# A bias add moved on GpSimd and a layer norm moved from VectorE to ScalarE in a three-part decoder layer on one Trainium2 core

## Chip, cores and metric

The kernel runs on one core of a Trainium2 chip. The metric is the device time in microseconds (us) of one execution; lower is better. The engines are called by their short names: PE (TensorE), DVE (VectorE), ACT (ScalarE), POOL (GpSimd), SP (the queue that issues most transfers).

## What is computed

For each of 4 batches of 512 tokens with 256 features (all in float32), three blocks follow one another, each added to its input and normalised without learned weights:

```python
x = _layernorm(x + _L0_attn_ref(x, ...), axis=-1)      # x1: gated recurrence over tokens
x = _layernorm(x + _L0_xattn_ref(x, ctx_1024, ...), axis=-1)   # x2: 16-head cross attention
x = _layernorm(x + _L0_ffn_ref(x, ...), axis=-1)       # x3: token-mixing feed-forward

def _layernorm(x, axis=-1, eps=1e-05):
    m = jnp.mean(x, axis=axis, keepdims=True)
    v = jnp.var(x, axis=axis, keepdims=True)
    return (x - m) / jnp.sqrt(v + eps)
```

The cross attention ends in `out @ W_o + b_o`. The bias `b_o` (256 numbers, `xbo` in the kernel, spread over all partitions) is the one that this change moves.

## The kernel before

**Stages.** After a prologue the kernel runs six steps `s` (stages). In stage `s` five batches are under way, one in each role: `r = s + 2` (recurrence), `o = s + 1` (gated output and x1), `b = s` (attention), `f = s - 1` (x2 and feed-forward), `e = s - 2` (the last norm). Numbers outside 0 to 3 mean that the role is empty. So in stage 1 batch 3 is in the recurrence, batch 2 gets its x1, batch 1 is in attention and batch 0 in feed-forward; in stage 2 there is no recurrence any more, and in stage 3 no x1.

**Slots and quarters.** Each stage has 16 slots `n` of 4 quarters `i`, written (n, i). Each engine has its own program, a loop over stages, slots and quarters that calls small functions of the roles (`projecting`, `gated_end`, `feed_forward`, `last_norm`, ...), which compare `at` with the quarter at which their piece belongs. These constants, written by hand, set the order on each engine; semaphores tie the engines. An engine works through its own list in order, so whatever waits holds all that is behind it.

**The loop of a quarter.** PE makes a score tile (L746, bank 5 or 6) and ACT its exponential into `PT` (L1294); a score tile needs the bank, so the exponential of two quarters before. PE makes tiles for the row maxima (L737), and DVE reduces each to one column of `MX` (L1725). These tiles rotate over two PSUM banks, in some quarters over more (`max_banks`). One slot behind, PE sums values (`PT` x `Vs`, L760) into bank 7. Every fourth slot ACT unloads bank 7 into `OT` (L1301), and DVE and ACT invert the denominators (`den`, L1745, L1324, L1326). At some places PE runs filler matmuls (L988 and L995) before a tile of maxima.

**The recurrence (stages 0 and 1).** Per element `e` of 16: POOL's product `W<-kT,W` (L2042), DVE's scan `W<-bank,W` (L1623), POOL's multiply `W<-qT,W` (L2053), which needs that scan; PE reduces four multiplies at a time (L717).

**What the change touches.** `x1b` holds x1 of two batches, in turn. When PE has transposed it (`gt1`), POOL adds the bias to it (L2116 for batch 0 in the prologue, L2075 for the others, in stage `o - 1` at (7,0)). In the next stage, at (3,0) and (3,2), DVE adds the attention's output (L1662; it waits for the bias add), takes the statistics (L1596, L1602), POOL makes the inverse deviation `rs[1]` (L2020, L2022, at (4,0)), and DVE normalises two tiles of 128 x 256 each at (4,1) and at (4,2) into `x2` (L1609, which also stands for the other norms: `x1b<-xtok` for x1 and `rl<-xr` for the last one). PE transposes `x2` at (5,3) and (6,0), ACT copies it (L1242), DVE mixes neighbouring tokens (`xk` L1676, then `xr` and `xk` L1683, two instructions each), and PE projects the result (L699 `fwr,xr`) from (8,0) on. For x1, ACT copies the two transposed halves into `x1T` (L1205), from which PE makes queries (L677 `x1T,xwq`). POOL's small steps `MP`/`MR` (L2087 to L2093) prepare the maxima for PE. The last batch's x2 has code of its own in the tail.

Of the kernel before, what the change touches and what calls it, by code (L numbers as in the profile page):

```python
# [5 lines left out]
ALU = mybir.AluOpType  # L6
# [5 lines left out]
P = 128  # L12
# [231 lines left out]
def count(per, b, n):  # L244


    return b * per + (n + FIRST)


def build(nc, t):  # L250
    ctx = ExitStack()
    with ctx:
# [5 lines left out]
        def sem(name, before=0):  # L258

            counting.append((ctx.enter_context(nc.semaphore(name)), FIRST + before))  # L260
            return counting[-1][0]
# [112 lines left out]
        Q_in = [sem(f"Q_in{g}") for g in range(NG)]  # L374
        m_step = sem("m_step", 3); m_parts = sem("m_parts", 1); m_in = sem("m_in")
        pv_done = sem("pv_done"); d_sh = sem("d_sh"); d_ln = sem("d_ln"); d_inv = sem("d_inv"); normal = sem("normal"); dense = [sem(f"dense{g}") for g in range(NG)]
        x2_done = sem("x2_done"); mix_p = sem("mix_p"); mix_done = sem("mix_done")
        r_abs = sem("r_abs"); r_exp = sem("r_exp"); r_ln = sem("r_ln"); r_ls = sem("r_ls"); r_sig = sem("r_sig")
        ka2 = sem("ka2"); f_mul = sem("f_mul"); x3_done = sem("x3_done"); o_out = sem("o_out")
# [6 lines left out]

        kT1, qT1 = xr[:, 0, :], xr[:, 1, :]
        nb = sb("nb", [P, NT])
        vh = rl[:, :, :].rearrange("p (j t) n -> p j (t n)", j=2)
        pick = PT[:, 0, 0:2, :].rearrange("p a (e n) -> p (a e) n", n=P)  # L390
        out_v = t["out"].rearrange("b (t p) d -> b p t d", p=P)
# [697 lines left out]
        def _(act):  # L1089
# [145 lines left out]
                    act.activation(parts[:, 1, :, :], full32[:, :, :], ACT.Copy).then_inc(Q_mid, 1)  # L1235

            def feed_forward(f, at):
                if at in ((6, 0), (6, 1)):
                    m = at[1]
                    act.wait_ge(*full_of(f"t{m}", f))  # L1240
                    act.wait_ge(mix_done, count(2, f, 0))
                    act.activation(x2T[:, m, 1:S + 1], bank(f"t{m}")[:, :], ACT.Copy).then_inc(emptied(f"t{m}"), 1)  # L1242
                if at in ((8, 1), (8, 3)):
                    m = at[1] // 2
                    act.wait_ge(*full_of(f"r{m}", f))
                    act.wait_ge(o_out, count(16, f, 0))
                    act.activation(rl[:, 2 * m:2 * m + 2, :], tokens(f"r{m}"), ACT.Copy).then_inc(emptied(f"r{m}"), 1)
                if at == (9, 0) and f == 0:
                    act.wait_ge(*read("r1", f))
                    act.wait_ge(x3_done, count(NT, f, 0))  # L1250
                    act.activation(ra[:, :, :], rl[:, :, :], ACT.Abs).then_inc(r_abs, 1)
                if at == (9, 3):
                    act.wait_ge(r_abs, count(1, f, 1))
                    act.activation(ra[:, :, :], ra[:, :, :], ACT.Exp, scale=1.0 if f else -1.0).then_inc(r_exp, 1)
                if at == (10, 2):
                    act.wait_ge(r_exp, count(1, f, 1))
                    act.activation(ra[:, :, :], ra[:, :, :], ACT.Ln, bias=one[:, :]).then_inc(r_ln, 1)
                if at in ((9, 1), (10, 1)) and f < LAST - 1:
                    m = at[0] - 9
                    act.wait_ge(*full_of(f"f{m}", f))  # L1260
                    act.wait_ge(*full_of("w1", f - 1))
                    act.activation(ka[:, m, :], bank(f"f{m}")[:, :], ACT.Relu).then_inc(emptied(f"f{m}"), 1)
                    if f == 0:
                        act.wait_ge(*read(f"f{m}", f))
                        act.activation(ka[:, m, :], ka[:, m, :], ACT.Square).then_inc(ka2, 1)
                if at == (11, 1):
                    act.wait_ge(r_ls, count(1, f, 1))
                    act.activation(ra[:, :, :], ra[:, :, :], ACT.Exp).then_inc(r_sig, 1)
# [282 lines left out]
        def _(dve):  # L1551
# [104 lines left out]
            def feed_forward(f, at):  # L1656
# [7 lines left out]
                if at in ((3, 1), (3, 3)):  # L1664
                    dve.wait_ge(*read(f"y{at[1] // 2}", f))
                    statistics(1, xb, f, at[1] // 2)
                if at in ((4, 1), (4, 2)):
                    dve.wait_ge(*full_of("t1", f - 1))
                    dve.wait_ge(x3_done, count(NT, f, 0))
                    norm(1, xb, x2, x2_done, f, ((0, 1), (2, 3))[at[1] - 1])  # L1670
# [331 lines left out]
        def _(pool):  # L2002
# [15 lines left out]
            def inverse_deviation(n, b):  # L2018
# [2 lines left out]
                pool.wait_ge(ve_done[n], count(1, b, 1))  # L2021
                pool.tensor_tensor(rs[n][:, :], rs[n][:, :], mhalf[:, :], ALU.pow).then_inc(rs_done[n], 1)  # L2022

            def normalise(b, g):
                pool.wait_ge(d_inv, count(NG, b, g + 1))
                pool.tensor_tensor(OT[:, g, :], OT[:, g, :], den[:, :], ALU.mult).then_inc(normal, 1)  # L2026
# [28 lines left out]
            def gated_end(o, at):  # L2055
                if at == (0, 3) and o > 1:
                    pool.wait_ge(z_sig, count(1, o, 1))
                    pool.tensor_tensor(kz[:, 1:3, :], kz[:, 1:3, :], ab[:, 1:3, :], ALU.mult).then_inc(gate_z, 1)
                if at == (1, 3):
                    pool.wait_ge(o_sq, count(1, o, 1))  # L2060
                    pool.wait_ge(gate_z, count(1, o, 1))
                    pool.tensor_tensor(oS[:, :, :], oS[:, :, :], kz[:, 1:3, :], ALU.mult).then_inc(o_gate, 1)
                if at == (2, 3):
                    pool.wait_ge(o_rs, count(1, o, 1))
                    pool.wait_ge(o_gate, count(1, o, 1))
                    pool.tensor_tensor(oS[:, :, :], oS[:, :, :], rsd.unsqueeze(1).broadcast_to([P, ND, S]),
                                       ALU.mult).then_inc(gated, 1)
                if at == (3, 2) and o > 1:
                    second_rest(K_mid, K_lo, o)
                if at == (5, 2):  # L2070
                    inverse_deviation(0, o)
                if at == (7, 0):
                    pool.wait_ge(w2_in, W2_ALL)
                    pool.wait_ge(*full_of("gt1", o))
                    pool.tensor_tensor(x1b[:, o % 2, :, :], x1b[:, o % 2, :, :], xbo[:, :].unsqueeze(1).broadcast_to([P, NT, D]),  # L2075
                                       ALU.add).then_inc(x1b_done, 1)

            def feed_forward(f, at):
                if at == (4, 0):
                    inverse_deviation(1, f)  # L2080
            def max_parts(b, g):

                pool.wait_ge(*read(f"m{4 * g + 3}.{NT - 2}", b))
# [18 lines left out]
            def prologue():  # L2102
# [6 lines left out]
                for e in range(DV):  # L2109
# [1 line left out]
                    second_product(e + 5)  # L2111
                pool.wait_ge(z_sig, count(1, 1, 1))
                pool.tensor_tensor(kz[:, 1:3, :], kz[:, 1:3, :], ab[:, 1:3, :], ALU.mult).then_inc(gate_z, 1)
                pool.wait_ge(w2_in, W2_ALL)
                pool.wait_ge(*full_of("gt1", 0))
                pool.tensor_tensor(x1b[:, 0, :, :], x1b[:, 0, :, :], xbo[:, :].unsqueeze(1).broadcast_to([P, NT, D]),  # L2116
                                   ALU.add).then_inc(x1b_done, 1)

            prologue()
            for s in STEPS:  # L2120
# [3 lines left out]
                for n in range(H):  # L2124
                    for i in range(NT):
# [9 lines left out]
                            feed_forward(f, (n, i))  # L2135
                        if f is not None and 0 < f < LAST:
                            squared(f, (n, i))
                        if o is not None:
                            gated_end(o, (n, i))
                        if r is not None:  # L2140
# [57 lines left out]
```

## Time and profile before

| | |
|---|---|
| median of 3 runs | 486.86 us |
| lowest and highest | 485.07 and 487.38 us |
| the profiled execution | 488.39 us |
| its span, first to last instruction | 486.4 us |
| granted TensorE clock, mean | 0.988 |
| busy: PE / DVE / ACT / POOL | 443.1 / 377.9 / 285.8 / 227.8 us |

The profile is of one execution. Busy time says how full an engine is, not whether anybody waits for it; for that the chain of work that ended last, and the timelines with the idle time in brackets, are read. Stage 0 runs from about 92 us, stage 1 from 191, stage 2 from 295, stage 3 from 386, and the tail from 458 us.

### The profile page before, as it was taken

What the parts mean: (1) busy time and instruction counts of PE and PEld (TensorE: products, weight loads), DVE (VectorE), ACT (ScalarE), POOL (GpSimd) and SP (SyncE); (2) the same over time, 40 slices, a digit from 0 to 9 for tenths busy, and PEclk for the clock granted to TensorE, in tenths of its full rate; (3) what the DMA queues carried; (4) which work ended last, traced back from release to release, by engine and by line L of the source; (5) the groups of instructions that cost most, each with busy time, mean ns of one, the idle gap of its engine ahead of it and who ended that gap; (6) DMA issues with size and microseconds to landing.
All of it is one profiled execution on the core that took longest, in us unless ns stands there. A gap on an engine that the chain in (4) does not pass through costs nothing.

```text
span 486.4 us, 6336 instructions
## 1 busy us (share of the span) xinstructions
PE 443.1 (91%) x1958; PEld 187.7 (39%) x1958; DVE 377.9 (78%) x640; ACT 285.8 (59%) x512; POOL 227.8 (47%) x226
## 2 busy tenths in 40 slices
PE   8999999999989899999989999998989988899994
PEld 3433543234332224353442324443433432334563
DVE  1798998967789876587998898599858589854475
ACT  3334463454577656654877766546686644777543
POOL 5477988651279983531589874424022011020100
PEclk8999999999999989999999999999999999999998
DMA  6736746244955404128924204220243310000101
GB/s 206 275 102 167 186 126 199 69 128 113 239 127 152 119 14 132 44 66 211 213 55 125 73 1 119 78 77 3 65 109 77 79 54 2 2 0 2 43 2 43
DMA packets 26512, 47.33 MB, mean 97 GB/s; under 512 B 5456, under 2 KB 16368, under 8 KB 26480
## 3 DMA queue, kind: packets, MB, share of 16 engines
q1 hardware_dynamic: 24512, 44.05, 34.2%
q10 hardware_dynamic: 1968, 2.88, 2.3%
q8 instruction: 16, 0.26, 0.2%
q14 instruction: 16, 0.13, 0.1%
HBM read 35.19 MB, written 9.96 MB: 93 GB/s over the span
## 4 chain that ended last, share of the span: by engine, by line
PE 56%; DVE 24%; ACT 8%; issue 6%; POOL 2%; DMA 2%; ACTq 1%; SPq 1%; DVEq 0%; POOLq 0%
PE bank L677 15%; PE bank L699 11%; DVE MX L1725 11%; PE bank L760 7%; PE bank L746 6%; PE bank L737 5%; ACT PT L1294 4%; PE bank L850 3%; PE bank L717 2%; DVE W L1623 2%; DVE st L1596 1%; DMA xT<-in_xT 1%; PE bank L979 1%; PE bank L988 1%; DVE den L1745 1%
## 5 line engine op out<-in xcount | busy, mean ns | idle before, releaser
L1725 DVE TENSOR_REDUCE MX<-bank 128x1 f32<-128x512 f32 x256 | 166.0, 681 | 63.7 <-PE bank L737 61.0
L1294 ACT ACTIVATE PT<-bank 128x512 f32<-128x512 f32 x256 | 144.5, 597 | 85.0 <-PE bank L746 80.2
L737 PE MATMUL bank<-KS,QS 96*128 96x512 bf16 x240 | 87.9, 384 | 17.8 <-DVE MX L1725 16.7
L746 PE MATMUL bank<-QS,KS 99*128 99x512 bf16 x256 | 94.2, 384 | 8.4 <-ACT PT L1294 7.3
L2053 POOL TENSOR_TENSOR W<-qT,W 128x512 f32<-128x512 f32 x48 | 63.2, 1320 | 23.0 <-DVE W L1623 10.1
L760 PE MATMUL bank<-PT,Vs 128*32 128x512 f32 x512 | 69.1, 611 | 2.7 <-ACT PT L1294 2.7
L746 PEld LDWEIGHTS bank<-QS,KS 99*128 99x128 bf16 x256 | 24.0, 97 | 95.4 <-issue 56.7
L737 PEld LDWEIGHTS bank<-KS,QS 96*128 96x128 bf16 x240 | 23.4, 98 | 64.5 <-DVE MX L1725 40.2
L2042 POOL TENSOR_TENSOR W<-kT,W 128x512 f32<-128x512 f32 x32 | 41.5, 1298 | 6.7 <-ACT kT L1142 6.7
L1623 DVE TENSOR_TENSOR_SCAN W<-bank,W 128x512 f32<-128x512 f32 x32 | 38.8, 1213 | 0.3 <-ACT bank L1157 0.3
L1868 DVE TENSOR_TENSOR_SCAN W<-bank,W 128x512 f32<-128x512 f32 x32 | 37.9, 1208 | 0.2 <-POOL W L2100 0.2
L2087 POOL TENSOR_TENSOR MP<-MX,zero 128x16 bf16<-128x16 f32 x15 | 3.6, 242 | 53.3 <-issue 34.0
L2053 POOL TENSOR_TENSOR W<-xr,W 128x512 f32<-128x512 f32 x16 | 21.2, 1331 | 8.3 <-DVE W L1868 8.3
L2020 POOL TENSOR_TENSOR rs<-mv,eps 128x4 f32<-128x4 f32 x9 | 1.8, 202 | 47.6 <-DVE mv L1602 47.6
L760 PEld LDWEIGHTS bank<-PT,Vs 128*32 128x32 f32 x512 | 10.3, 108 | 27.7 <-issue 23.8
L2026 POOL TENSOR_TENSOR OT<-OT,den 128x512 f32<-128x512 f32 x9 | 12.2, 1361 | 17.8 <-ACT den L1326 17.8
L2100 POOL TENSOR_TENSOR W<-xr,W 128x512 f32<-128x512 f32 x16 | 20.2, 1272 | 0.1
L2033 POOL TENSOR_TENSOR ka<-ka 128x512 f32<-128x512 f32 x4 | 4.2, 1039 | 30.9 <-DVE ka L1696 19.1
L717 PE MATMUL bank<-W,hsel 128*32 128x512 f32 x128 | 17.0, 605 | 0.8 <-POOL W L2053 0.7
L988 PE MATMUL bank<-identb 128*128 128x512 bf16 x62 | 17.7, 380 | 0.1
L699 PE MATMUL bank<-wo,oS 128*128 128x256 f32 x64 | 15.1, 381 | 0.4 <-DVE oS L1892 0.4
L699 PE MATMUL bank<-fwr,xr 128*128 128x256 f32 x64 | 15.2, 381 | 0.1
(233 smaller groups left out, 732.8 us busy)
## 6 DMA issues: line engine op xcount, KB each, us to landing
W<-v_rows SPq DMA_DIRECT2D x20, 512.0 KB, 9.9
k_parts<-parts SPq DMA_DIRECT2D x24, 128.0 KB, 2.3
KS<-k_parts SPq DMA_DIRECT2D x16, 192.0 KB, 3.5
q_parts<-parts SPq DMA_DIRECT2D x24, 128.0 KB, 2.3
QS<-q_parts SPq DMA_DIRECT2D x16, 192.0 KB, 3.5
cT<-in_cT SPq DMA_DIRECT2D x4, 512.0 KB, 4.6
xtok<-in_x SPq DMA_DIRECT2D x4, 512.0 KB, 6.6
W<-v_rows ACTq DMA_DIRECT2D x4, 512.0 KB, 5.9
```

Of the source, the lines that this page charges most:

```text
L677: ins = pe.matmul(out, w_of(k), x_of(k), start=(k == 0), stop=(k == ND - 1))
L699: ins = pe.matmul(bank(name, b)[:, half * D:(half + 1) * D], x[:, k, tt * P:(tt + 1) * P], w[:, k, :], start=(k == 0), stop=(k == tiles - 1))
L717: ins = pe.matmul(bank(f"o{g}", a)[32 * j:32 * j + 32, :], hsel[:, i, :], W[:, 4 * q + j, :], start=(i == 0), stop=(i == 1))
L737: pe.matmul(bank(n, b)[:, :], QS[0:NS, h, i * P:(i + 1) * P], KS[0:NS, h, :], start=True, stop=True).then_inc(filled(n, b), 1)
L746: pe.matmul(bank(name, b)[:, :], KS[0:NR, h, kt * P:(kt + 1) * P], QS[0:NR, h, :], start=True, stop=True).then_inc(filled(name, b), 1)
L760: ins = pe.matmul(bank(f"pv{g}")[32 * j:32 * j + 32, :], Vs[:, kt, 4 * g + j, :], PT[:, n % 2, j, :], start=(kt == 0), stop=(kt == NT - 1))
L1294: act.activation(PT[:, n % 2, j, :], bank(name, b)[:, :], ACT.Exp).then_inc(emptied(name, b), 1)
L1623: dve.tensor_tensor_scan(W[:, e, :], bank("decay", r)[:, :], W[:, e, :], 0.0, ALU.mult, ALU.add).then_inc(s_done, 1)
L1725: dve.tensor_reduce(MX[:, NT * h + i:NT * h + i + 1], bank(n, b)[:, :], AX.X, ALU.max).then_inc(emptied(n, b), 1)
L1868: dve.tensor_tensor_scan(W[:, e, :], bank("decay", r)[:, :], W[:, e, :], 0.0, ALU.mult, ALU.add).then_inc(s_done, 1)
L2042: pool.tensor_tensor(W[:, e, :], kT[:, :], W[:, e, :], ALU.mult).then_inc(u_pool, 1)
L2053: pool.tensor_tensor(W[:, e, :], qT1 if r == 1 else qT[:, :], W[:, e, :], ALU.mult).then_inc(p_done, 1)
```

## The change

It moves POOL's bias add of every batch. Batch 0's goes from the end of the prologue into stage 0, (4,1); those of batches 1 and 2 go from (7,0) of the stage before to (2,0) of the stage in which the batch is in attention; batch 3's goes from (7,0) of stage 2 to (12,0) of stage 3. And it moves the norm of x2 of batches 1 and 2 (in stages 2 and 3) from DVE at (4,1) and (4,2) to ACT at (4,3) and (5,0), as `Identity` with a scale and a bias per token; the bias, minus mean times inverse deviation, comes from two small new steps of POOL. Batch 0's x2 stays on DVE.

```diff
 @@ scalar engine @@
             def feed_forward(f, at):
+                if at in ((4, 3), (5, 0)) and f:
+                    half = at[0] - 4
+                    act.wait_ge(nb1_set, count(1, f - 1, 1))
+                    act.wait_ge(*full_of("t1", f - 1))
+                    act.wait_ge(x3_done, count(NT, f, 0))
+                    for tt in (2 * half, 2 * half + 1):
+                        act.activation(x2[:, tt, :], x1b[:, f % 2, tt, :], ACT.Identity, bias=nb1[:, tt:tt + 1],
+                                       scale=rs[1][:, tt:tt + 1]).then_inc(x2_done, 1)
...
-                if at in ((4, 1), (4, 2)):
+                if at in ((4, 1), (4, 2)) and f == 0:
                     dve.wait_ge(*full_of("t1", f - 1))
                     dve.wait_ge(x3_done, count(NT, f, 0))
                     norm(1, xb, x2, x2_done, f, ((0, 1), (2, 3))[at[1] - 1])
...
+            def negative_mean(f):
+
+                pool.wait_ge(rs_done[1], count(1, f, 1))
+                pool.wait_ge(x2_done, count(NT, f, 0))
+                pool.tensor_tensor(nb1[:, :], mv[1][:, :, 0], rs[1][:, :], ALU.mult).then_inc(nb1_mul, 1)
+                pool.wait_ge(nb1_mul, count(1, f - 1, 1))
+                pool.tensor_tensor(nb1[:, :], zero[:, 0:NT], nb1[:, :], ALU.subtract).then_inc(nb1_set, 1)
...
-                if at == (7, 0):
+
+            def attending(b, at):
+                if at == ((4, 1), (2, 0), (2, 0), (12, 0))[b]:
                     pool.wait_ge(w2_in, W2_ALL)
-                    pool.wait_ge(*full_of("gt1", o))
-                    pool.tensor_tensor(x1b[:, o % 2, :, :], x1b[:, o % 2, :, :], xbo[:, :].unsqueeze(1).broadcast_to([P, NT, D]),
+                    pool.wait_ge(*full_of("gt1", b))
+                    pool.tensor_tensor(x1b[:, b % 2, :, :], x1b[:, b % 2, :, :], xbo[:, :].unsqueeze(1).broadcast_to([P, NT, D]),
                                        ALU.add).then_inc(x1b_done, 1)

             def feed_forward(f, at):
                 if at == (4, 0):
                     inverse_deviation(1, f)
+                    if f:
+                        negative_mean(f)
...
-                pool.wait_ge(w2_in, W2_ALL)
-                pool.wait_ge(*full_of("gt1", 0))
-                pool.tensor_tensor(x1b[:, 0, :, :], x1b[:, 0, :, :], xbo[:, :].unsqueeze(1).broadcast_to([P, NT, D]),
-                                   ALU.add).then_inc(x1b_done, 1)
...
+                        if b is not None:
+                            attending(b, (n, i))
```

POOL in stage 1 around (7,0), before: products of the recurrence (L2042), a normalisation of `OT`, and the bias add (L2075) between two products.

```order
L2042 TENSOR_TENSOR W<-kT,W 128x512
L2026 TENSOR_TENSOR OT<-OT,den 128x512
L2042 TENSOR_TENSOR W<-kT,W 128x512
L2075 TENSOR_TENSOR x1b<-x1b,xbo 128x1024
L2042 TENSOR_TENSOR W<-kT,W 128x512
L2053 TENSOR_TENSOR W<-qT,W 128x512
L2042 TENSOR_TENSOR W<-kT,W 128x512
```

The same place of POOL with the change (the line numbers are those of the changed file).

```order
L2060 TENSOR_TENSOR W<-kT,W 128x512
L2044 TENSOR_TENSOR OT<-OT,den 128x512
L2060 TENSOR_TENSOR W<-kT,W 128x512 x2
L2071 TENSOR_TENSOR W<-qT,W 128x512
L2060 TENSOR_TENSOR W<-kT,W 128x512
```

The bias add is gone, and the third product follows the second directly.

POOL in stage 2 around (2,0), before: the four small steps of the maxima, then the gated product `oS`.

```order
L2087 TENSOR_TENSOR MP<-MX,zero 128x16
L2088 TENSOR_TENSOR MR<-MX,MP 128x16
L2089 TENSOR_TENSOR MP<-MR,zero 128x16
L2093 TENSOR_TENSOR MP<-MR,MP 128x16
L2066 TENSOR_TENSOR oS<-oS,ab 128x1024
```

The same place with the change.

```order
L2109 TENSOR_TENSOR MP<-MX,zero 128x16
L2110 TENSOR_TENSOR MR<-MX,MP 128x16
L2111 TENSOR_TENSOR MP<-MR,zero 128x16
L2115 TENSOR_TENSOR MP<-MR,MP 128x16
L2095 TENSOR_TENSOR x1b<-x1b,xbo 128x1024
L2084 TENSOR_TENSOR oS<-oS,ab 128x1024
```

The bias add of batch 2 now stands right behind the fourth small step. Stage 1 has the same rows there.

ACT in stage 2 from (3,1) to (5,3), before: exponentials (`PT`) and the unloading of a value bank (`OT`).

```order
L1221 ACTIVATE parts<-full 128x1024
L1294 ACTIVATE PT<-bank 128x512 x7
L1301 ACTIVATE OT<-bank 128x512
L1294 ACTIVATE PT<-bank 128x512 x4
L1273 ACTIVATE mrow<-bank 48x128
```

The same place of ACT with the change (`x` is the tile `x2`, `nb` is `nb1`).

```order
L1223 ACTIVATE parts<-full 128x1024
L1304 ACTIVATE PT<-bank 128x512 x6
L1246 ACTIVATE x<-x1b,nb,rs 128x256 x2
L1304 ACTIVATE PT<-bank 128x512
L1311 ACTIVATE OT<-bank 128x512
L1246 ACTIVATE x<-x1b,nb,rs 128x256 x2
L1304 ACTIVATE PT<-bank 128x512 x4
L1283 ACTIVATE mrow<-bank 48x128
```

One pair of norm activations stands ahead of exponential (4,3), the other between the unloading and exponential (5,0).

## Rows read from the trace of the kernel before

**Rows 1.** The page, part 4: shares by engine of the chain that ended last.

```profile
PE 56%; DVE 24%; ACT 8%; issue 6%; POOL 2%; DMA 2%; ACTq 1%; SPq 1%; DVEq 0%; POOLq 0%
```

**Rows 2.** Timeline, POOL, stage 0: start us, us, instruction, idle before it and releaser.

```profile
125.42 0.22 POOL L2087 TENSOR_TENSOR MP<-MX,zero 128x16 bf16<-128x16 f32 x1 [13.55 <-DVE MX L1725]
...
139.68 2.35 POOL L2075 TENSOR_TENSOR x1b<-x1b,xbo 128x1024 f32<-128x1024 f32 x1
...
151.02 1.26 POOL L2053 TENSOR_TENSOR W<-qT,W 128x512 f32<-128x512 f32 x1 [0.40 <-DVE W L1623]
```

**Rows 3.** Timeline, POOL, stage 1.

```profile
205.29 2.36 POOL L2066 TENSOR_TENSOR oS<-oS,ab 128x1024 f32<-128x1024 f32 x1 [2.57 <-ACT ab L1199]
...
240.24 2.80 POOL L2075 TENSOR_TENSOR x1b<-x1b,xbo 128x1024 f32<-128x1024 f32 x1
...
245.92 1.71 POOL L2042 TENSOR_TENSOR W<-kT,W 128x512 f32<-128x512 f32 x1
249.93 1.27 POOL L2053 TENSOR_TENSOR W<-qT,W 128x512 f32<-128x512 f32 x1 [2.29 <-DVE W L1623]
```

**Rows 4.** Timeline, DVE, stage 1 (the first row without POOL beside it).

```profile
211.04 1.22 DVE L1566 TENSOR_TENSOR full<-full,parts 128x1024 f32<-128x1024 f32 x1
...
241.95 1.21 DVE L1623 TENSOR_TENSOR_SCAN W<-bank,W 128x512 f32<-128x512 f32 x1
...
243.66 2.85 DVE L1683 SCALAR_TENSOR_TENSOR xk<-xk,muk,x2T 128x512 f32<-128x512 f32 x2
246.43 2.28 DVE L1566 TENSOR_TENSOR full<-full,parts 128x1024 f32<-128x1024 f32 x1
```

**Rows 5.** Timeline, PE, stage 1: the max tile behind DVE's stretch.

```profile
252.20 0.39 PE L737 MATMUL bank<-KS,QS 96*128 96x512 bf16 x1 [1.07 <-DVE MX L1725]
```

**Rows 6.** Timelines of DVE, POOL, DVE and PE, stages 0 and 2.

```profile
132.55 1.33 DVE L1609 TENSOR_SCALAR x1b<-xtok,mv,rs 128x256 f32<-128x256 f32 x1
...
338.84 2.81 POOL L2075 TENSOR_TENSOR x1b<-x1b,xbo 128x1024 f32<-128x1024 f32 x1
...
339.36 2.85 DVE L1683 SCALAR_TENSOR_TENSOR xr<-xk,mur,x2T 128x512 f32<-128x512 f32 x1
...
344.70 1.89 PE L699 MATMUL bank<-fwr,xr 128*128 128x256 f32 x8
```

**Rows 7.** Timelines of DVE, POOL and PE, stage 2 around (2,0).

```profile
308.11 1.37 DVE L1609 TENSOR_SCALAR rl<-xr,mv,rs 128x256 f32<-128x256 f32 x4
309.40 0.69 DVE L1725 TENSOR_REDUCE MX<-bank 128x1 f32<-128x512 f32 x1
...
308.67 0.24 POOL L2093 TENSOR_TENSOR MP<-MR,MP 128x16 bf16<-128x16 f32 x1
...
311.01 0.60 PE L737 MATMUL bank<-KS,QS 96*128 96x512 bf16 x2
```

**Rows 8.** Timelines of ACT, PE and DVE: a norm on ACT, and stage 2.

```profile
61.13 2.08 ACT L1488 ACTIVATE x1b<-xtok,nb,rs 128x256 f32<-128x256 f32 x4 [0.25 <-DVE nb L1945]
...
327.69 0.61 ACT L1301 ACTIVATE OT<-bank 128x512 f32<-128x512 f32 x1
...
338.03 0.62 ACT L1205 ACTIVATE x1T<-bank 128x512 f32<-128x512 f32 x1
...
328.35 1.25 PE L988 MATMUL bank<-identb 128*128 128x512 bf16 x5
...
334.84 0.39 PE L737 MATMUL bank<-KS,QS 96*128 96x512 bf16 x1 [1.48 <-DVE MX L1725]
...
339.08 1.88 PE L677 MATMUL bank<-x1T,xwq 128*128 128x512 f32 x4
...
326.39 0.73 DVE L1609 TENSOR_SCALAR x<-x1b,mv,rs 128x256 f32<-128x256 f32 x2
```

**Rows 9.** Timeline, ACT, stage 3 from exponential (4,2) on.

```profile
409.10 1.08 ACT L1294 ACTIVATE PT<-bank 128x512 f32<-128x512 f32 x2 [2.59 <-PE bank L746]
...
414.07 0.63 ACT L1324 ACTIVATE den<-den 128x512 f32<-128x512 f32 x1
```

More of the change, by code:

```diff
@@ L376, in build @@
         pv_done = sem("pv_done"); d_sh = sem("d_sh"); d_ln = sem("d_ln"); d_inv = sem("d_inv"); normal = sem("normal"); dense = [sem(f"dense{g}") for g in range(NG)]
+        nb1_mul = sem("nb1_mul"); nb1_set = sem("nb1_set")
         x2_done = sem("x2_done"); mix_p = sem("mix_p"); mix_done = sem("mix_done")
@@ L388, in build @@
         nb = sb("nb", [P, NT])
+        nb1 = sb("nb1", [P, NT])
         vh = rl[:, :, :].rearrange("p (j t) n -> p j (t n)", j=2)
```

## The prediction

> **What bounds the kernel now.** I read the chain that ended last first: it changes engines all the time, mostly PE, then DVE, with POOL at 2% [rows 1]. No engine is the bound throughout, so every moved operation has to be judged where it stands. I then went along the chain and the timelines of the stretches that the change touches. In them a stage is a loop of four engines: PE makes a score tile, ACT takes its exponential, PE makes a tile of maxima, DVE reduces it. DVE and POOL are further tied by one thing that the timeline shows. A TENSOR_SCALAR of DVE, of which two alone take 0.73 us [rows 8], lasts 1.33 us while a POOL product runs, and the second instruction of the mix, issued at 339.36, ends at 342.21, 0.56 us after the bias add that runs from 338.84 to 341.65 [rows 6]. The one that stands behind waits for the other's end. Reductions and scans that read a PSUM bank show none of this: the scan at 241.95 keeps its 1.21 us beside POOL's work [rows 4].
>
> **The bias add, taken away.** Four adds of 128x1024 on POOL, 2.35 us free of DVE and 2.80 beside it [rows 2, 3].
> Prologue end: POOL next needs maxima of DVE, long after; 0.
> Stage 0, at (7,0): the add at 139.68 goes, but the multiply of 151.02 starts when a scan of DVE ends, after 0.40 us of idleness [rows 2]. POOL's lead ends there, DVE was not waiting for it: 0, at most 0.4.
> Stage 1: the add at 240.24 goes. The next product takes its place; the multiply of the first scan needs that scan's end, 241.95 + 1.21 = 243.16 [rows 4], and starts at 243.24 (POOL starts 0.08 us after a scan, as at 249.93 [rows 3], where the scan ended at 249.85). It keeps the first mix instruction of DVE (queued at 243.66) out until 244.5, the next product the second one until about 246.2; the pair ends near 246.75, where it ended at 246.51, so +0.25. But then POOL waits for the second scan, and the subtraction behind the pair, which took 2.28 us beside POOL's product of 245.92 to 247.63, takes its free time of 1.22 [rows 3, 4]: -1.06. Together DVE is 0.8 us early, and PE's tile at 252.20, which waited 1.07 us for DVE [rows 5], moves by as much: **-0.8**. It could be 0 (if the scans stay) or -1.9 (if the pair too loses its waits).
> Stage 2: without the add at 338.84 the second mix instruction ends near 340 instead of 342.21. But PE starts its first product with that result at 344.70 without waiting [rows 6]: 0. Cover lost, it would be -2.
>
> **The bias add, put back.** Stage 0 at (4,1): it lands in front of 13.55 us of idleness [rows 2], beside reductions only; 0.
> Stage 1 at (2,0): behind the four small steps of the maxima, in a hole of 2.57 us before the gated product [rows 3]; 2.35 fits; 0.
> Stage 2 at (2,0): the same place, but DVE here has the last norm of batch 0, four TENSOR_SCALAR from 308.11 on, 0.32 us apart, the fourth at 309.07. POOL's last small step starts at 308.67, 0.24 us long, so the add is queued at 308.85, during the third [rows 7]. The fourth comes behind it and waits for 309.1 + 2.35 = 311.45; it ends near 311.6 instead of 309.48. The reduction behind it (309.40) is 2.1 us late and frees its bank at 312.2; the second of PE's two max tiles of 311.01, issued 0.22 us later, needs that bank (two rotate here): 312.2 - 311.23 = **+1.0**. POOL's gated product starts 0.1 us late, which its reader, eight quarters on, does not see. Bounds: 0, if the fourth slips in first, to 2.1.
> The Trainium skill, page "SBUF — State Buffer", section "Who interferes with whom", says that the port pair that VectorE and GpSimd share is an exclusive lock: the one that issued first has it for its whole instruction and the other is fully blocked. By a shared bandwidth instead, the fourth instruction would be stretched by some tenths, and this term would be near 0. The trace agrees with the lock (342.21 against 341.65).
> Stage 3 at (12,0): nothing waits for the add before the tail, and DVE's instruction there is queued ahead of it; 0.
>
> **Norm of x2 on ACT.** Removed from DVE: two pairs per stage, 0.73 us a pair [rows 8]. Added to ACT: four activations of 128x256 took 2.08 us, so 0.5 each, 1.0 a pair [rows 8]. The added negated mean, two POOL steps of about 0.3 us behind the deviation, is ready over 2 us before ACT needs it in stage 2 and 0.8 before in stage 3; hidden.
> Where they stand matters: both pairs come after exponential (4,2), the second one behind the unloading of a value bank. Queued behind them are exponentials (4,3) and (5,0), and the unloading.
> Stage 2: the unloading (327.69) moves by 1.0, and with it PE's filler at 328.35, which starts as the unloading ends [rows 8]. All of PE is 1.0 late until its wait of 1.48 us for DVE at 334.84 takes it up; DVE is itself 0.65 early there, since its second pair stood on the chain. But ACT is packed from its next row copy to the second x1T copy, which ends at 338.03 + 0.62 = 338.65; PE projects from it at 339.08 [rows 8]. Slack 0.4 against 1.0 late: **+0.65**. The relief of DVE is lost behind it. Bounds: -0.65 (ACT catches up) and +2.0 (both pairs paid).
> Stage 3: the same insertion behind 409.10: exponential (4,3) 410.6, unloading 411.1, second pair 411.5, exponentials (5,0), (5,1), (5,2) at 412.5, 413.0, 413.6 (the last waits for PE's score), so the logarithm of the denominators stands at 414.1; it stood at 414.07 and waited for DVE [rows 9]. DVE gains up to 1.3 us, ACT loses them: **0**, with bounds -1.3 and +2.0. The x2 tiles are ready before PE's transposes in both stages.
>
> **Sum**: -0.8 + 1.0 + 0.65 + 0 = +0.85 us. The profiled execution took 488.39 us (span 486.4), so it would take 489.2; it is 1.5 us above the median 486.86 of the three runs shown, and against the median the forecast is 487.7. I call changes of over 0.5% (2.4 us) measurable here, since the runs before already lie 0.5% apart.
>
> **Rivals.**
> (a) DVE's relief counts. If ACT's delay finds slack, DVE's 0.65 and 1.3 come through beside stage 1's 0.8, and the add does not collide at (2,0): 486.86 - 2.75 = 484.1. For it: DVE is the second engine of the chain [rows 1]. Against: ACT has 0.4 us of slack at the x1T copies. Chance 0.17, with its neighbours (stage 1's whole -1.9) down to 483.
> The Trainium skill, page "Perfetto Trace Analysis", section "Optimizing Scalar/DVE Operations", says that offloading to ScalarE may make sense if DVE is saturated. By that rule the time would be this rival's. The trace does not bear it out well: PE waits for DVE at some tiles only (1.48 us at 334.84), and DVE waits for PE at others.
> (b) Slower: ACT becomes the bound. Each pair stands in front of an exponential that PE's next score but one needs. If PE cannot use its waits for DVE, stages 2 and 3 pay 2.0 each: -0.8 + 1.0 + 4.0 = +4.2, 491.1. It decides once the path from (4,3) to (6,3) has under 0.5 us of slack in both stages. Against: PE waits 1.48 us for DVE in that stretch of stage 2 [rows 8]. Chance 0.15.
> (c) The add does not collide: everything as forecast, but the (2,0) term 0: 486.7. It needs POOL's small steps to come 0.3 us later against DVE's norm; both hang on the same reduction, so their distance should hold. Chance 0.15.
> (d) POOL's chain in stages 0 and 1 gives back all 2.35 and 2.80: 481.7. For it: POOL has its 2% of the chain [rows 1], and its products are closely packed there. Against: the wait at 151.02. Chance 0.03.
> The forecast: 0.5, its own range 486.3 to 489.0.
>
> **How the numbers follow.** Low 483.9 takes in the point of (a), and high 490.2 a collision at its upper bound of 2.1 with one of (b)'s two stages in part; outside lie (d) with (a)'s far end (0.07) and (b)'s core (0.12). Faster: (a) in most of its width and (d), 0.18. Slower: (b), and a collision of 2.1 with it, 0.15. Same: the rest, 0.67.
>
> **What would show it.** In the profile after: stage 1's subtraction near 1.22 us and the tile wait at 252 shorter; in stage 2 one TENSOR_SCALAR of the last norm over 2 us long and PE's max tile waiting 1 us for DVE; the mix instructions of stage 2 free of the 2.85; ACT's pairs at 1.0 each and the filler of stage 2 a microsecond later against its tile; ACT, not DVE, ahead of the denominators in stage 3. I am wrong if the fourth instruction keeps 0.40, if PE waits for ACT at (5,1) to (5,3) longer than before, or if stage 1 keeps its length.

## The result: no clear change, on the slow side

| | before | after |
|---|---|---|
| median, 22 runs each | 486.94 us | 488.64 us |
| lowest and highest | 484.79 and 488.55 | 485.69 and 488.99 |
| ratio after / before | | 1.0031 (95%: 1.0019 to 1.0043) |
| the profiled execution / its span | 488.39 / 486.4 us | 487.53 / 485.6 us |
| busy PE / DVE / ACT / POOL | 443.1 / 377.9 / 285.8 / 227.8 | 443.0 / 374.8 / 289.6 / 228.3 |

By these medians the change costs 1.7 us. The interval does not reach 1, and the size stays within the 0.5% below which I call a change not measurable here. When the same two kernels were timed again later, beside the experiments, the ratio was 1.0024 (1.0010 to 1.0037) and the median after 487.47. The runs of either kernel fall into three groups, and how many fall into each moves a median more than the change does:

| group medians (runs) | shortest | middle | longest |
|---|---|---|---|
| before, 110 runs in all | 485.05 (31) | 486.99 (66) | 488.40 (13) |
| after, 34 runs in all | 485.87 (2) | 487.42 (16) | 488.87 (16) |

Group against group, the change costs 0.8, 0.4 and 0.5 us. The mean granted clock goes with the groups: 0.995 to 0.998, 0.991 to 0.993 and 0.988 to 0.989 in the kernel before, and 0.996 to 0.997, 0.991 to 0.995 and 0.988 to 0.991 in the changed one. These are stretches of the kernel before and then of the changed one (columns: stretch, its length, busy PE, PEld, DVE, ACT, POOL, then the granted clock, DMA share, GB/s):

```profile
5.00:10.00 5.00, 3.72 (x10) 1.79 (x9) 1.64 (x6) 1.44 (x2) 4.04 (x1) 0.75 0.65 204
10.00:15.00 5.00, 5.00 (x11) 2.09 (x11) 0.69 (x1) 3.63 (x6) 3.89 (x3) 0.91 1.01 345
170.00:175.00 5.00, 4.33 (x13) 0.77 (x13) 4.01 (x7) 1.77 (x4) 4.73 (x4) 0.66 0.26 44
```

```profile
5.00:10.00 5.00, 4.24 (x14) 1.74 (x12) 1.64 (x6) 1.58 (x3) 3.56 (x1) 1.00 0.51 148
10.00:15.00 5.00, 5.00 (x13) 2.26 (x12) 1.48 (x3) 3.38 (x6) 4.38 (x3) 1.00 0.98 336
170.00:175.00 5.00, 5.00 (x18) 1.17 (x16) 3.05 (x5) 1.48 (x4) 3.42 (x5) 0.66 0.00 2
```

Both executions have part of 170 to 175 at the lower level (1.2 instead of 2.4 GHz). The kernel before has a second such dip between 5 and 15, where the two programs run the same instructions. That is why the changed kernel's own execution is shorter than the one it is compared with: it is 1.57 us ahead at the first value group, which stands in stage 0, and I take these out below. Of the 22 runs of the first comparison 13 of after and 3 of before are in the longest group.

**Where the time went.** PE sums values in 64 groups of eight matmuls (`bank<-PT,Vs`), one per slot of stages 0 to 3. Their start times in two traces, subtracted, show each microsecond where it arises; between two such places the difference stands still to 0.02 us, but for single groups.

The chain that ended last answers to [rows 1]: DVE's share is down from 24% to 18%, ACT's up from 8% to 12%.

```profile
PE 57%; DVE 18%; ACT 12%; issue 7%; POOL 2%; ACTq 1%; DMA 1%; SPq 0%; DVEq 0%; POOLq 0%
```

*Stage 1.* VectorE's timeline after, the place of [rows 4]; then GpSimd's, the place of [rows 3]; then PE's tile of maxima of [rows 5] (columns: start, length, engine, line, operation and tiles, and idle time before with its releaser):

```profile
242.05 3.08 DVE L1693 SCALAR_TENSOR_TENSOR xk<-xk,muk,x2T 128x512 f32<-128x512 f32 x2
245.05 1.21 DVE L1576 TENSOR_TENSOR full<-full,parts 128x1024 f32<-128x1024 f32 x1
246.19 1.21 DVE L1633 TENSOR_TENSOR_SCAN W<-bank,W 128x512 f32<-128x512 f32 x1
...
242.85 1.72 POOL L2060 TENSOR_TENSOR W<-kT,W 128x512 f32<-128x512 f32 x1
247.47 1.27 POOL L2071 TENSOR_TENSOR W<-qT,W 128x512 f32<-128x512 f32 x1 [2.90 <-DVE W L1633]
...
249.75 0.39 PE L739 MATMUL bank<-KS,QS 96*128 96x512 bf16 x1 [0.22 <-DVE MX L1735]
```

The mix pair takes 3.08 instead of 2.85, the subtraction 1.21 instead of 2.28 (2.28 beside POOL's product, which now comes only after 2.90 us of idleness). PE waits 0.22 instead of 1.07. From there on all is **0.84 us earlier**.

*Stage 2, (2,0).* VectorE, GpSimd and PE after, the place of [rows 7]:

```profile
305.66 3.42 DVE L1619 TENSOR_SCALAR rl<-xr,mv,rs 128x256 f32<-128x256 f32 x4
309.00 1.87 DVE L1735 TENSOR_REDUCE MX<-bank 128x1 f32<-128x512 f32 x3
...
306.21 0.24 POOL L2115 TENSOR_TENSOR MP<-MR,MP 128x16 bf16<-128x16 f32 x1
306.42 2.50 POOL L2095 TENSOR_TENSOR x1b<-x1b,xbo 128x1024 f32<-128x1024 f32 x1
...
309.73 0.39 PE L739 MATMUL bank<-KS,QS 96*128 96x512 bf16 x1 [0.79 <-DVE MX L1735]
```

The four norm instructions take 3.42 us instead of 1.37, the maximum behind them is late, and PE waits for it: **0.96 us later**.

*Stage 2, ScalarE.* ScalarE's timeline after, the place of [rows 8] up to the `x1T` copy, then PE's filler and projection:

```profile
325.73 1.08 ACT L1246 ACTIVATE x<-x1b,nb,rs 128x256 f32<-128x256 f32 x2
326.71 0.58 ACT L1304 ACTIVATE PT<-bank 128x512 f32<-128x512 f32 x1
327.19 0.59 ACT L1311 ACTIVATE OT<-bank 128x512 f32<-128x512 f32 x1
327.66 1.09 ACT L1246 ACTIVATE x<-x1b,nb,rs 128x256 f32<-128x256 f32 x2
...
337.33 0.61 ACT L1207 ACTIVATE x1T<-bank 128x512 f32<-128x512 f32 x1
...
327.83 1.25 PE L990 MATMUL bank<-identb 128*128 128x512 bf16 x5
338.04 1.95 PE L679 MATMUL bank<-x1T,xwq 128*128 128x512 f32 x4
```

Against a shift of -1.49 ahead of this place (where all of the above adds up), the second `x1T` copy is at -0.70, so ScalarE arrives 0.8 us late, and the projection that stood at 339.08 is 0.45 us late; it now starts 0.10 us after the copy's end where it had 0.43. The value groups behind stand **0.52 us later**.

*Stage 3.* VectorE's last step and ScalarE ahead of the logarithm of the denominators (the last row; [rows 9] has it before), after, and then before:

```profile
411.70 0.73 DVE L1755 STREAM_SHUFFLE den<-OT 128x512 f32<-128x512 f32 x1
411.74 1.67 ACT L1304 ACTIVATE PT<-bank 128x512 f32<-128x512 f32 x3
413.31 0.62 ACT L1334 ACTIVATE den<-den 128x512 f32<-128x512 f32 x1
```

```profile
413.29 0.74 DVE L1745 STREAM_SHUFFLE den<-OT 128x512 f32<-128x512 f32 x1
413.38 0.60 ACT L1294 ACTIVATE PT<-bank 128x512 f32<-128x512 f32 x1 [1.72 <-PE bank L746]
```

The logarithm is 0.76 us ahead of 414.07, the same 0.76 as everywhere in the stage: **0**. But the 0 is a balance. Before, the logarithm came 0.04 us behind VectorE's end at 414.03, with ScalarE idle for 0.1 us. After, VectorE ends at 412.43, 0.88 us ahead of the logarithm, and what the logarithm follows is ScalarE's own row of three exponentials, without a gap. VectorE's gain is there, and ScalarE's load takes up whatever it could have given.

*What was not foreseen.* At the end of stage 2 (groups at 378 and 383) another 0.30 us is lost. PE waits there for a small transfer that ScalarE issues. The issue and the waiting score, after, and then before:

```profile
377.06 0.72 ACTq L1285 DMA_DIRECT2D QS<-mrow  x1
379.64 0.39 PE L748 MATMUL bank<-QS,KS 99*128 99x512 bf16 x1 [0.20 <-DMA QS<-mrow]
```

```profile
378.13 0.72 ACTq L1275 DMA_DIRECT2D QS<-mrow  x1
380.40 0.39 PE L746 MATMUL bank<-QS,KS 99*128 99x512 bf16 x1 [0.19 <-DMA QS<-mrow]
```

From issue to score it is 2.58 us in one and 2.27 in the other. In the second trace of the changed kernel this stretch is only 0.16 longer than before, and in one of the kernel before with an unused tile (e11) 0.15 longer: a transfer whose landing varies from run to run, not the change.

### The profile page after: what moved, and what is told of

It reads as the page before. It is cut to its first block, busy times and chain, and to the rows that moved or that the text cites. A ratio compares the mean times of both kernels' runs of the same rounds, so it can differ in the third digit from the quotient of the medians.

```text
span 485.6 us, 6344 instructions
## 1 busy us (share of the span) xinstructions
PE 443.0 (91%) x1958; PEld 187.0 (39%) x1958; DVE 374.8 (77%) x632; ACT 289.6 (60%) x520; POOL 228.3 (47%) x230
## 4 chain that ended last, share of the span: by engine, by line
PE 57%; DVE 18%; ACT 12%; issue 7%; POOL 2%; ACTq 1%; DMA 1%; SPq 0%; DVEq 0%; POOLq 0%
PE bank L679 15%; PE bank L701 12%; DVE MX L1735 8%; PE bank L762 8%; PE bank L748 6%; PE bank L739 5%; ACT PT L1304 5%; PE bank L852 3%; PE bank L719 2%; PE bank L990 1%; PE bank L981 1%; DVE W L1633 1%; DVE W L1878 1%; ACT den L1334 1%; POOL W L2071 1%
## 5 line engine op out<-in xcount | busy, mean ns | idle before, releaser
L679 PE MATMUL bank<-x1T,xwq 128*128 128x512 f32 x32 | 15.1, 599 | 0.4
```

The lines of the kernel that those rows point to most:

```text
L679: ins = pe.matmul(out, w_of(k), x_of(k), start=(k == 0), stop=(k == ND - 1))
```

## Experiments

All steps in one table: how much longer (+) or shorter (-) each stretch is than in the kernel before, by the value groups of one trace each (differences of medians over the groups between two places, good to 0.02 us). "Landing" is what the end of the program behind the last group adds. Differences from dips of the clock (in the prologue and at 170 us) are not in it. Last, the ratio of times with its 95% interval, and the middle group's median (486.99 before).

| kernel | stage 1 | (2,0) | (4,2) to (6,3) | rest of 2 | stage 3 | landing | ratio | middle |
|---|---|---|---|---|---|---|---|---|
| after | -0.84 | +0.96 | +0.52 | +0.20 | 0.00 | -0.01 | 1.0031 (1.0019-1.0043) | 487.42 |
| after, again | -0.84 | +0.96 | +0.51 | -0.04 | -0.01 | 0.00 | 1.0024 (1.0010-1.0037) | 487.41 |
| e1 bias | -0.84 | +0.97 | 0.00 | +0.13 | 0.00 | +0.43 | 1.0042 (1.0023-1.0062) | 488.16 |
| e2 norm | 0.00 | 0.00 | +0.53 | +0.06 | +0.01 | 0.00 | 1.0023 (1.0001-1.0044) | 487.30 |
| e3 apart | -0.84 | 0.00 | +0.52 | -0.02 | +0.01 | -0.01 | 0.9996 (0.9976-1.0017) | 486.59 |
| e4 bias apart | -0.83 | +0.01 | 0.00 | +0.03 | 0.00 | +1.15 | 1.0016 (0.9994-1.0039) | 486.89 |
| e5 early | -0.84 | 0.00 | -0.45 | -0.10 | +0.08 | -0.01 | 0.9980 (0.9962-0.9997) | 485.68 |
| e7 clean | -0.84 | 0.00 | -0.01 | -0.02 | -0.01 | -0.01 | 0.9984 (0.9968-1.0000) | 485.95 |
| e8 declared | -0.01 | -0.01 | -0.01 | +0.16 | -0.01 | +0.91 | 1.0049 (1.0031-1.0067) | 487.88 |
| e9 halves | -0.84 | -0.01 | +0.52 | -0.09 | 0.00 | 0.00 | 1.0001 (0.9980-1.0021) | 486.28 |
| e10 both | -0.83 | 0.00 | -0.45 | +0.17 | 0.00 | 0.00 | 0.9979 (0.9959-1.0000) | 485.44 |
| e11 tile | 0.00 | 0.00 | 0.00 | -0.02 | -0.01 | 0.00 | one run, 488.37 | |

**e1, the bias adds alone; e2, the norm alone.** Do the terms stand apart?

In e1 ScalarE's block and `negative_mean` go, and VectorE's condition is the old one:

```diff
-                if at in ((4, 1), (4, 2)) and f == 0:
+                if at in ((4, 1), (4, 2)):
```

In e2 the condition `f == 0` and ScalarE's block stay, and the four adds are at their old places:

```diff
+                if at == (7, 0):
+                    add_bias(o)
...
+                add_bias(0)
```

> The bias adds stand where the change puts them, but the norm of x2 stays on VectorE for all batches. The theory (the terms stand apart and add): stage 1 is 0.84 us shorter than before, the collision at (2,0) of stage 2 costs 0.95, and nothing else moves, so the span is within 0.2 us of before (+0.1). In the profile, the four TENSOR_SCALARs of the last norm in stage 2 take over 3 us together. Rival: the collision is not the bias add's but comes from the other edit as well; then the value rows of stage 2 around slot 3 come no later than before, and the span is 0.8 shorter. The unforeseen 0.30 at the end of stage 2 would be absent if it belongs to the norm and present if it belongs to the bias add taken from (7,0).

> Only the norm of x2 of batches 1 and 2 goes to ScalarE; every bias add stands at its old place. The theory: stage 1 as before (0), no collision at (2,0) (0), ScalarE's pairs cost 0.5 net in stage 2, and the 0.30 at the end of stage 2 belongs here: +0.8 us against before. Rival: with the bias add back at (7,0) of stage 2, where it holds VectorE's second mix instruction until 342, VectorE stays late and the relief is lost there: +1.5 or more. Rival on the other side: the pairs cost nothing without the moved bias add: 0.

Every step comes back alone and to 0.02 us: stage 1 and the collision belong to the bias add, the +0.52 to the norm. The two add up to the change. The 0.30 at the end of stage 2, which I expected in one of the two, belongs to neither: the same step is 0.16 in e1 and 0.36 in e2, where PE had come 0.29 us early to it. So e2 sums to +0.6, not to the +0.8 expected. e2's 0.52 also stands with the bias add back at (7,0) of stage 2, so the cover that I gave that add held. But e1 is 1.2 us above before in its middle group where its value groups sum to +0.26. Its program ends 0.43 us later behind the last of them, which I took up with e4; the rest of the 1.2 is not accounted for in its one trace.

**e3, batch 2's add one slot later; e4, the same without the norm.**

```diff
-                if at == ((4, 1), (2, 0), (2, 0), (12, 0))[b]:
+                if at == ((4, 1), (2, 0), (3, 0), (12, 0))[b]:
```

> The changed kernel with one number changed: batch 2's bias add at (3,0) of stage 2 instead of (2,0), behind the gated product, beside reductions only. The theory of the exclusive port: all four TENSOR_SCALARs of the last norm take 1.3 us together again and the kernel is 0.95 us faster than the changed kernel, so level with before (-0.1). Rival: what delays PE at 310 is the gated product, which now comes first by 2.4 us and meets the norm's fourth instruction in the same way: then no gain, +0.8 against before.

> Bias adds moved, with batch 2's at (3,0), and the norm of x2 on VectorE: the -0.84 of stage 1 alone. Theory: 0.8 us faster than before by the profiles, 486.0 to 486.3 in the median. If the gated product meets the norm instead, it is level with before. If the more frequent longer runs of the changed kernel come from its stage 0 (bias adds of batches 0 and 3 gone from there), they are as frequent here as there.

In e3 the four norm instructions are short again:

```profile
304.13 1.37 DVE L1619 TENSOR_SCALAR rl<-xr,mv,rs 128x256 f32<-128x256 f32 x4
```

and the 0.96 is gone; the gated product does not meet the norm. e4 has the -0.83 alone in its value groups, as expected, and yet its runs are level with before. The miss is at the end, where the last output lands 1.15 us late.

**e9, the add in two halves, at the place of the collision.** Does VectorE's instruction wait for the bias add as a whole, or are both slowed?

```diff
+                    if b == 2:
+                        pool.tensor_tensor(x1b[:, 0, 0:2, :], x1b[:, 0, 0:2, :], xbo[:, :].unsqueeze(1).broadcast_to([P, 2, D]),
+                                           ALU.add)
+                        pool.tensor_tensor(x1b[:, 0, 2:4, :], x1b[:, 0, 2:4, :], xbo[:, :].unsqueeze(1).broadcast_to([P, 2, D]),
+                                           ALU.add).then_inc(x1b_done, 1)
```

> The changed kernel, with batch 2's bias add at (2,0) of stage 2 cut into two adds of 128x512, one after the other. If one engine holds the port for its whole instruction and the other's queued instruction comes next, the last norm's fourth TENSOR_SCALAR waits for one half only: the four take 2.2 us together instead of 3.4, the maximum behind them is about 1.2 us earlier, and since PE's wait there was 0.95 us, the collision's whole cost is gone: the value rows behind slot 3 of stage 2 stand 0.95 us earlier than in the changed kernel. Rival: the two halves run back to back ahead of the fourth instruction, or the two engines share bandwidth: no gain (0).

```profile
307.19 2.33 DVE L1619 TENSOR_SCALAR rl<-xr,mv,rs 128x256 f32<-128x256 f32 x4
309.43 0.68 DVE L1735 TENSOR_REDUCE MX<-bank 128x1 f32<-128x512 f32 x1
...
307.95 1.41 POOL L2096 TENSOR_TENSOR x1b<-x1b,xbo 128x512 f32<-128x512 f32 x1
309.32 1.32 POOL L2098 TENSOR_TENSOR x1b<-x1b,xbo 128x512 f32<-128x512 f32 x1
```

The four take 2.33 us (2.2 expected). The first half ends at 309.36 and the fourth instruction at 309.52, while the second half goes on to 310.64: it waited for one half only. The same work on POOL, at the same place, now costs PE nothing (-0.01 against +0.96). The Trainium skill, page "SBUF — State Buffer", section "Who interferes with whom", calls this an exclusive lock for the whole instruction; these traces agree with it. They show besides that a waiting instruction gets its turn between two of the other engine's.

**e5, ScalarE's norms ahead of an idle wait; e10, the same with stage 3 on ScalarE too.** Is it ScalarE's work that costs, or its place? In both, batch 2's add is at (3,0).

```diff
-                if at in ((4, 3), (5, 0)) and f:
-                    half = at[0] - 4
+                if at == (4, 2) and f == 1:
...
-                    for tt in (2 * half, 2 * half + 1):
+                    for tt in range(NT):
```

In e5 VectorE normalises x2 in stage 3 again (`f == 2`); in e10 ScalarE's pairs of `f == 2` stay at (4, 3) and (5, 0).

> Batch 2's bias add at (3,0) of stage 2, and ScalarE normalises x2 in stage 2 only, all four tiles at once at (4,2), ahead of the exponential that waits 2.9 us for PE there; in stage 3 the norm is VectorE's again. If it was the place of the pairs on ScalarE that cost the 0.5 us, the norms vanish in that idle time and part of VectorE's relief shows: 0.5 to 1.1 us faster than the same kernel with the pairs at (4,3) and (5,0) by the value rows behind stage 2. Rival: ScalarE's work costs the same wherever it stands, since the exponentials behind it are late again: 0. Rival: the deviation comes too late, the exponential at (4,2) waits for it and all is 1 us later.

> The version with batch 2's add at (3,0) and all four tiles of x2 at (4,2) on ScalarE in stage 2, and in stage 3 the two pairs on ScalarE at (4,3) and (5,0) as in the changed kernel. The forecast for stage 3 was 0: the value rows of stage 3 keep their distances to within 0.2 us of the version that leaves stage 3 to VectorE, and the time in each group of runs is the same. Rival: VectorE's relief in stage 3 (up to 1.3 us) comes through: up to 1.3 faster; or ScalarE pays there: up to 2.0 slower.

ScalarE and PE in e5:

```profile
322.31 2.07 ACT L1245 ACTIVATE x<-x1b,nb,rs 128x256 f32<-128x256 f32 x4 [0.62 <-POOL nb L2039]
324.57 1.09 ACT L1303 ACTIVATE PT<-bank 128x512 f32<-128x512 f32 x2 [0.19 <-PE bank L748]
...
335.70 0.61 ACT L1207 ACTIVATE x1T<-bank 128x512 f32<-128x512 f32 x1
...
336.40 1.96 PE L679 MATMUL bank<-x1T,xwq 128*128 128x512 f32 x4
```

The same four instructions (2.07 us) fit between two exponentials, and the second still waits 0.19 us for PE. The stretch goes from +0.52 to -0.45: 0.97 us for the place alone, 0.52 of it ScalarE's delay and 0.45 VectorE's relief, which had been buried under it. In stage 3 the two engines come out level: e5 (norm on VectorE) and e10 (norm on ScalarE) have the same value groups there to 0.08 us, and 485.68 against 485.44 in the middle group. That is the net of gain and load. No run relieves VectorE in stage 3 without loading ScalarE, so what the relief alone is worth there is not shown. Both kernels have lower medians than both originals, e5 by 1.1 us (485.66 against 486.72); the interval of e10 reaches 1.0000.

**e7, e8, e11: what made e1 and e4 end late.** e1 and e4 still declare the tile `nb1` and two semaphores that nothing uses. e7 is e4 without them; e8 is the kernel before with them; e11 with the tile only.

```diff
+        nb1_mul = sem("nb1_mul"); nb1_set = sem("nb1_set")
...
+        nb1 = sb("nb1", [P, NT])
```

> The kernel before with nothing changed but the places of the four bias adds, (4,1), (2,0), (3,0), (12,0); no new tile or semaphore. Stage 1's -0.84 alone by the value rows. The two earlier kernels with VectorE's norm landed their last output 0.4 and 1.1 us late, beside a packet of program code that a DMA engine moved at 484.5 and 482.0; the kernel before had that packet at 487.0, after the last landing. If the two semaphores declared and not used put the packet there, the last output lands after 2.2 us here and the time is 0.8 us under before in each group of runs: median near 486.2. If the earlier end of the program puts it there, the end is again 0.4 to 1.1 us longer and the kernel is level with before.

> The kernel before with one tile of 128x4 and two semaphores declared more and never used. Theory one (declarations cost nothing but move the program's code): the value rows stand as before, the time in each group of runs is that of before within 0.2 us. Theory two (the declarations are why the changed kernels show more runs with clock dips, 1.3 dips a run against 0.84): as many dips here as with the change, and a median of 487.5 or more. If neither shows, the dips belong to something else that the change moved or to chance.

> The kernel before with only the tile of 128x4 declared, without the two semaphores. If the semaphores move the packet of program code that delayed the last landing, both last outputs land after 2.2 us here and the packet comes after them, as before; if the tile does it, the last one lands after about 3 us again.

The last 4 us of transfers, in e8 and then in the kernel before (busy share of the 16 DMA engines in tenths by 0.1 us from 484 on, GB/s, queues, and the median from issue to landing of the last output):

```profile
DMA  1799999999999899300100000000000000000000
GB/s 61 256 348 358 358 307 297 358 379 338 348 338 420 307 317 307 113 0 20 20 0 10 10 20 31 0 0 0 0 0 0 0 0 0 0 0 0 0 0 0
q14 instruction: 1, 0.01, 1.0%
out<-rl SPq DMA_DIRECT2D x1, 256.0 KB, 3.1
```

```profile
DMA  9999999999999972000000000000000000200002
GB/s 338 358 328 338 328 276 369 359 348 369 369 338 338 348 246 82 0 0 0 0 0 0 0 0 0 0 0 0 0 0 0 0 0 0 82 0 0 0 0 82
q14 instruction: 2, 0.02, 1.3%
out<-rl SPq DMA_DIRECT2D x1, 256.0 KB, 2.2
```

`q14 instruction` is a transfer of program code, 8 KB. In the kernel before two of them stand at 487.5 and 487.9, behind the last output and behind the span's end at 486.4 (the expectation of e7 says 487.0, which is 0.5 us too early). In e8 the first is at 485.2, among the output's packets; from 485.7 on only single packets trickle, until 486.5, and the output lands after 3.1 us instead of 2.2. The declarations cost the kernel before 0.9 us in the middle group (487.88, of 2 runs) and 1.1 in the longest (of 5), with the value groups where they were (up to 0.16). Without them (e7) the -0.84 arrives in the time: 0.9984. The tile alone (e11, one run) does nothing: packets at 487.5 and 487.9, landing 2.2. So it takes the two semaphores, alone or with the tile; the semaphores by themselves were not run. e1, e4 and e8 all end late and all have such a packet beside the last output (at 484.5, 482.0 and 485.2). In the changed kernel, e2, e3, e5, e9 and e10, where other numbers of instructions stand on the engines, the last one is at 451 to 456, and the last output lands after 2.2 us. So the changed kernel does not pay this. (Another queue of the same kind moves 16 KB at 466 to 476 in all kernels, ahead of the last output.) That the packet itself delays the output is read from its place in three traces and its absence in the others, not from a kernel that moves it alone.

My second theory for e8, more clock dips from the declarations, asked for as many longest runs as with the change and a median of 487.5 or more. It got 5 of 7 runs in the longest group, against 13 of 110 for the kernel before, and 489.37. The record as a whole points the same way: the kernels that declare the two semaphores have 48 of 125 runs in the longest group, those that do not (before, e7, e11) 15 of 123, and in each of the four sets timed together the share is higher with them. e7, which moves the bias adds without the declarations, has 1 of 12. So the longer runs seem to go with the declarations rather than with the moved work. It is not a clean case: e3 and e5 have only 2 of 12 each, and how a declaration brings a dip about no run shows.

**The changed kernel again.**

> The changed kernel once more, beside the others. By the steps that the value rows show it stands 0.4 to 0.8 us above before in each group of runs (about 485.7, 487.5, 488.9). If its longer runs were chance, they are as frequent here as with before and the median is near 487.5; if they belong to it, again more than half of the runs are above 488.5.

Its groups are at 486.04, 487.41 and 488.87, and its steps those of the first trace to 0.01 us up to the end of stage 2. Only 3 of 12 runs are in the longest group, where it had been 13 of 22. The steps of this trace sum to +0.58 us and those of the first to +0.83, the varying transfer included. The groups differ by somewhat less (0.4 to 0.8), and part of that lies outside the span: time less span is 1.8 us on average in the changed kernel and 2.0 to 2.1 in the kernel before. No run shows what makes this difference.

## Why the prediction held, and where it did not

The forecast was +0.85 us, no clear change, and the range 483.9 to 490.2 holds both medians. The terms that it names measured +0.64 together. That the first trace sums to +0.83 is luck, since 0.20 of it arises at the end of stage 2, where the forecast has nothing; and that the second median, 487.47, lies near the 487.7 depends on which groups its runs fell into. Step by step, by the prediction's own terms:

- *Stage 1, -0.8*: measured -0.84, alone as well (e7). Both parts of the sum are there: +0.23 for the pair (0.25), -1.07 for the subtraction (1.06). Right.
- *(2,0), +1.0*: measured +0.96; gone when the add moves (e3) and when it is halved (e9). Right in mechanism and size. Rival (c), no collision, falls.
- *ScalarE's pairs in stage 2, +0.65*: measured +0.52. The mechanism is right (e2, e5), the size 0.13 off. The term's own numbers, 1.0 late less a slack of 0.4, give 0.6 and not 0.65; and I took ScalarE to arrive 1.0 us late at the `x1T` copies where it came 0.8 late, with 0.33 of the slack used and 0.07 more in the first projection (1.95 instead of 1.88).
- *Stage 3, 0*: right, and in the way forecast: ScalarE, not VectorE, now stands ahead of the logarithm, and the two shifts cancel there. e10 against e5 confirms the net. Rival (b) needed 2.0 in both stages.
- *Stage 0, stage 1's (2,0), (12,0), the mix of stage 2: 0*: right to 0.04 us. The mix shows the largest loss of a wait (its second instruction takes 0.74 us instead of 2.85) and still moves nothing. The *prologue's* 0 can be told to 0.12 us only, from the second trace, which has the clock dips of the kernel before.
- *Rival (a)*, the relief counts: it fell for this change but e5 shows that it was there, 0.45 us in stage 2, to be had by another place for the same instructions. The Trainium skill's page "Perfetto Trace Analysis", section "Optimizing Scalar/DVE Operations", says that offloading to ScalarE may make sense if VectorE is saturated. VectorE is busy for 78% of the span here, and the move paid only once ScalarE's hole was used (e5).
- *Missed*: that the time scatters by whole groups. The prediction put the new median at 487.7; it came out as 488.64 and then 487.47. I set my sum against one profiled execution, "1.5 us above the median", and did not ask why it was. The clock row of its page had the reason: it begins with an 8, and the stretch from 5 to 10 us stands at 0.75. The changed kernel meets the longest group more often (16 of 34 runs against 13 of 110), as do most kernels with its declarations, and no term of the sum was for that.
- *Missed*: the end of the program. No step looked at transfers of code. It cost the changed kernel nothing, but the edit in e4's form would have been priced some 1.1 us wrong.

## What to carry to other kernels

Before an operation moves to another engine, look for that engine's idle wait and put it there: the same 2.07 us cost 0.52 at one place and gave 0.45 one or two quarters earlier. When GpSimd gets a long SBUF operation, look at what VectorE holds in the same two microseconds, and cut the operation in halves if it cannot move. And compare two traces at a repeated landmark, row by row, before believing a median that differs by less than the spread of the runs.

## What the runs showed that I had not expected

- Run times of one kernel fall on three groups about 1.9 and 1.4 us apart (485.05, 486.99, 488.40 before); single traces differ by stretches at a lower granted clock (0.75 at 5 to 10 us, 0.66 at 170 to 175), each worth some 1.6 us: e3 and e4 lack the one at 170 and are 1.6 us shorter from there on. PE was busy 4.18 of the 5 us ahead of it in the kernel before and 3.51 in the changed one, but 3.50 in e3 as well, so these rows do not tell what brings it.
- Two unused semaphores (with an unused tile): +0.91 us in the last landing (3.1 us instead of 2.2), with a code packet at 485.2 instead of 487.5, and 5 of 7 runs in the longest group.
- A 12 KB transfer took 2.27 to 2.63 us from issue to the matmul that waits for it, among executions of nearly the same program.
